# Sums of scaled keys by adding transfers, and a seventh split key tile, in a convolved attention on one core

### What does this kernel compute?

```python
Q = (query @ Wq.T + bq).reshape(b, s, h, dh).transpose(0, 2, 1, 3)   # 16 heads of 8, s = 2048
K = (query @ Wk.T + bk).reshape(b, s, h, dh).transpose(0, 2, 1, 3)
scores = jnp.einsum('bhqd,bhkd->bhqk', Q, K) / np.sqrt(dh)
x = scores.transpose(0, 2, 1, 3).reshape(b * s, h, s)
x = lax.conv_general_dilated(x, conv_w, (1,), [(1, 1)], dimension_numbers=('NCW', 'OIW', 'NCW'))
scores = (x + conv_b[None, :, None]).reshape(b, s, h, s).transpose(0, 2, 1, 3)
out = jnp.einsum('bhqk,bhkd->bqhd', softmax(scores), V).reshape(b, s, e)
```

### What does the change do?

Key tile 10 joins the key tiles whose probabilities GpSimd splits, in heads 1 to 14. For the keys of heads 2 to 15 the two sums `acc + tap` are no longer GpSimd instructions: GpSimd issues a transfer from `tap` into `acc`, 128 rows of 2048 f32, that adds to what is there, and waits for its landing at a later step; head 1 keeps its instructions. The tap products, the high keys and split 2 change places in GpSimd's order, as the diff shows.

```diff
-SPLIT, SPLIT_FIRST, HI_BY_ACT = (0, 2, 4, 6, 8, 12), (6, 8, 12), ()
+SPLIT, SPLIT_FIRST, HI_BY_ACT = (0, 2, 4, 6, 8, 10, 12), (6, 8, 12), ()
...
-POOL_STEPS = ["tap0", "tap1", "sum1", "tap2", "sum2", "khi", "dif", "klo", "values", "values_hi", "values_lo"]
+POOL_STEPS = ["tap0", "tap1", "tap2", "khi", "dif", "klo", "values", "values_hi", "values_lo"]
...
-            def tap_sum(g, t):
-
-                step(nc.gpsimd.tensor_tensor(acc, acc, tap, ALU.add), g, f"sum{t}")
+            def first_sum(t):
+
+                nc.gpsimd.tensor_tensor(acc, acc, tap, ALU.add).then_inc(first_sums, 1)
+                pool.wait_ge(first_sums, t)
+
+            def start_sum():
+
+                nc.gpsimd.dma_start(acc, tap, accum_op=ALU.add).then_inc(taps_summed, 16)
+
+            def sum_landed(g, t):
+
+                pool.wait_ge(taps_summed, 16 * (2 * (g - 2) + t))
...
                 split(h, 0)
                 if new:
                     tap_product(h + 2, 0)
-                split(h, 2)
                 if h:
                     result(h - 1)
                 if new:
                     tap_product(h + 2, 1)
+                    start_sum()
+                split(h, 2)
                 split(h, 4)
                 if new:
-                    tap_sum(h + 2, 1)
+                    sum_landed(h + 2, 1)
+                    tap_product(h + 2, 2)
+                    start_sum()
                 split(h, 6)
-                if new:
-                    tap_product(h + 2, 2)
                 split(h, 8)
                 if new:
-                    tap_sum(h + 2, 2)
+                    sum_landed(h + 2, 2)
+                    high_keys(h + 2)
                 split(h, 10)
                 if new:
-                    high_keys(h + 2)
                     pair_keys(h + 2)
                 split(h, 12)
                 split(h, 14)
```

More of the change, by code:

```diff
@@ L369, in attention @@
     first_ready, first_values_ready, pool_step = sem("first_ready"), sem("first_values_ready"), sem("pool_step")
+    first_sums, taps_summed = sem("first_sums"), sem("taps_summed")
     max_done, dif_ready, max_ready = sem("max_done"), sem("dif_ready"), sem("max_ready")
@@ L517, in first_head_keys @@
                 tap_product(1, 1)
-                tap_sum(1, 1)
+                first_sum(1)
                 tap_product(1, 2)
-                tap_sum(1, 2)
+                first_sum(2)
                 high_keys(1)
```

### What did one profiled run look like?

How to read it: one execution, slowest core, us unless ns; L and a number is a source line. 1 busy time by engine, 2 the same in 40 slices (tenths; PEclk the granted TensorE clock), 3 DMA queues, 4 the chain that set the end, 5 groups by cost and what they waited for, 6 DMA issues and landing times. The chain is left out here.

```text
span 1484.2 us, 23516 instructions
## 1 busy us (share of the span) xinstructions
PE 1418.5 (96%) x8781; PEld 662.3 (45%) x8781; DVE 1192.8 (80%) x2192; ACT 1046.7 (71%) x1202; POOL 1056.3 (71%) x514
## 2 busy tenths in 40 slices
PE   6899999999999999999999999999999499899997
PEld 3433444444444444444444444444444266565664
DVE  6788888888888888888888888888878778756464
ACT  5777777777777877777777777777767455556564
POOL 2966989888898989897988989897510034455554
PEclk9999999999999999999999999999999789999999
DMA  1000001000000001000001000002021000000000
GB/s 41 1 15 21 17 15 15 15 16 19 18 16 15 15 15 22 15 16 15 15 15 22 15 15 15 16 18 76 15 64 57 1 1 1 2 9 7 0 7 8
DMA packets 25186, 25.98 MB, mean 18 GB/s; under 512 B 12536, under 2 KB 13312, under 8 KB 25088
## 3 DMA queue, kind: packets, MB, share of 16 engines
q1 hardware_dynamic: 25088, 24.68, 7.2%
HBM read 23.50 MB, written 1.17 MB: 17 GB/s over the span
## 5 line engine op out<-in xcount | busy, mean ns | idle before, releaser
L766 DVE TENSOR_TENSOR probs<-score_pv_ps,shift 128x512 f32<-128x512 f32 x1024 | 665.1, 686 | 157.9 <-PE score_pv_ps L613 157.8
L721 ACT ACTIVATE probs<-probs,cb_all 128x1024 f32<-128x1024 f32 x512 | 587.7, 1148 | 176.8 <-DVE probs L766 173.6
L611 PE MATMUL score_pv_ps<-q_hi,kc_hi 128*128 128x512 f16 x1024 | 389.5, 380 | 1.7 <-DVE probs L766 0.9
L612 PE MATMUL score_pv_ps<-q_lo,kc_hi 128*128 128x512 f16 x1024 | 388.1, 379 | 0.0
L613 PE MATMUL score_pv_ps<-q_hi,kc_lo 128*128 128x512 f16 x1024 | 388.1, 379 | 0.0
L684 ACT ACTIVATE dif_abs<-max_ps 128x1024 f32<-128x1024 f32 x248 | 252.0, 1016 | 89.7 <-PE max_ps L569 86.8
L749 DVE CUSTOM_DVE_ANT_0 dif_abs<-max_ps,dif_abs 128x1024 f32<-128x1024 f32 x248 | 301.3, 1215 | 0.3 <-ACT dif_abs L684 0.3
L886 POOL TENSOR_TENSOR a_lo<-a,a_hi 128x512 f16<-128x512 f32 x128 | 148.0, 1163 | 124.6 <-ACT a_hi L949 117.5
L506 POOL TENSOR_TENSOR wdT_lo<-probs,wdT_hi 128x2048 f16<-128x2048 f32 x44 | 180.5, 4102 | 3.7
L611 PEld LDWEIGHTS score_pv_ps<-q_hi,kc_hi 128*128 128x128 f16 x1024 | 99.6, 97 | 180.9 <-DVE probs L766 56.1
L506 POOL TENSOR_TENSOR wuT_lo<-probs,wuT_hi 128x2048 f16<-128x2048 f32 x43 | 176.4, 4102 | 3.6
(11 more groups left out here) (204 smaller groups left out, 1721.4 us busy)
## 6 DMA issues: line engine op xcount, KB each, us to landing
shift<-shift_rows SPq DMA_DIRECT2D x60, 256.0 KB, 3.6
kc_scratch<-L_ffn_W_down SPq DMA_DIRECT2D x2, 1024.0 KB, 5.0
x<-L_attn_query SPq DMA_DIRECT2D x4, 256.0 KB, 3.8
out<-x SPq DMA_DIRECT2D x4, 256.0 KB, 2.4
shift_rows<-negmax SPq DMA_DIRECT2D x60, 2.0 KB, 1.4
taps_all<-L_attn_conv_w SPq DMA_DIRECT2D x8, 3.0 KB, 2.3
w_raw<-L_attn_Wq SPq DMA_DIRECT2D x1, 64.0 KB
w_raw<-L_attn_Wk SPq DMA_DIRECT2D x1, 64.0 KB
```

Source lines behind the costliest of these rows:

```text
L611: nc.tensor.matmul(dst, kc_hi[:, h % 3, ks], q_hi[:, qs], start=True, stop=False)
L612: nc.tensor.matmul(dst, kc_hi[:, h % 3, ks], q_lo[:, qs], start=False, stop=False)
L721: nc.scalar.activation(two, two, ACT.Exp, bias=cb_all[:, 0, h:h + 1], scale=1.0 / SQD).then_inc(exp_done, 1)
L766: nc.vector.tensor_tensor(probs[:, (h * NT + kt) % PRING, c, :], score_bank(h, s), shift[:, par, c, :], ALU.add).then_inc(sub_done, 1)
```

### How fast was the old version?

| | before |
|---|---|
| median of 3 runs | 1486.1 us (1485.75 to 1486.59) |
| profiled execution, its own time | 1485.96 us |
| its span in the profile | 1484.2 us |
| TensorE busy (matmul), whole span | 1418.5 us, 96% |
| VectorE, ScalarE, GpSimd busy | 1192.8, 1046.7, 1056.3 us |
| mean granted clock of TensorE | 0.987 of full speed |
| from 472 to 540 us (about one head): TensorE busy | 68.00 us |
| same stretch: VectorE, ScalarE, GpSimd busy | 59.24, 52.25, 60.56 us |
| same stretch: granted clock, share of the DMA engines | 1.00, 0.09 |

### What happened to the run time?

About level: a run takes 0.23% less time than it did.

The changed kernel took 1482.71 us (median of 15 runs, 1480.80 to 1483.35) against 1485.75 us (15 runs, 1483.90 to 1488.47): a ratio of 0.9977, 95% interval 0.9969 to 0.9985. It is faster, by 0.23% or 3.0 us, about half of the 6.3 us between the 1486.1 us of before and the 1479.8 us forecast. The profiled execution took 1482.9 us, its span 1481.1 us.

The account below looks back on a forecast made before the run. TensorE was taken to bound the attention heads; fourteen swaps saving about 0.46 us each, 6.4 us all on the path if GpSimd keeps up, took 1486.1 us to 1479.8 us, range 1478.0 to 1486.0.

Parts of the forecast that it names:

- The pace of TensorE: Attention heads: TensorE sets the pace, busy 68.00 of 68.00 us from 472 to 540, at full clock, never made to wait.
- The saving of a swapped tile: TensorE, heads 1 to 14: replacing one f32 probabilities-times-V tile by a split one saves about 0.46 us, fourteen 6.4 us.
- GpSimd's time: GpSimd per head: loses two 4.56 us sums, gains a split of 1.90 and 4.10; 3.1 us less before issuing transfers.
- The issue of a transfer: GpSimd in the heads: issuing two transfers is priced by no row; 1 us allowed for each.
- the 10 allowed: Adding transfers in the heads: landing may take up to 10 us, estimated from twice a plain 1 MB transfer's 5.0 us.
- the 15 at which the forecast saw the change fail: Adding transfer of 15 us: pair differences at about 534, TensorE waits 2 us in 14 heads, time near 1508 us.
- The pair differences: GpSimd in a head: done at about 529, set by split 10; TensorE wants them at tile 56 of 64, near 532.
- the experts' stage is untouched: Behind the attention heads: the experts' stage does not change; no cost was put there.
- the 0.2% at which the forecast divided its chances: Whole kernel: chance of faster by over 0.2% 0.75, within 0.2% 0.07, slower by over 0.2% 0.18.

### Why was the prediction right in its direction and wrong in its size?

- **The main cause of the measured outcome.** TensorE, which sets the pace in the attention heads, had 5.98 us less work there, since one f32 tile of probabilities times V became a cheaper split one in 14 heads. Of these 5.98 us, 2.30 were lost at the end of the attention block, where all engines meet: the drain of GpSimd, an instruction with which each engine ends the block, lasted 2.911 us in place of 0.606, since 28 transfers had been issued. With the transfers and without the seventh split the drain was 2.909 us and the kernel took 1.0017 of the time before. With two transfers in place of 28 it was 0.794 us. With a drain put earlier, where GpSimd waits for 65 us anyway, the last one was 0.610 us; in two comparisons with the kernel before, the kernel with this early drain came to 0.9966 and 0.9970 of its time, the changed one to 0.9977 and 0.9980. The intervals of these overlap, so that the gain in time is shown only roughly.
- **The pace of TensorE** was rightly read: it was busy without a gap in heads 1 to 13, before and after, and neither the transfers nor GpSimd's new order made it wait there.
- **The saving of a swapped tile** was put at 0.46 us and measured 0.43. The forecast took 0.89 us for an f32 tile, from a product that had only one, and subtracted 0.43 for a split one. The tile that went was the second f32 tile of its product, and without it the product was 0.86 us shorter. Fourteen heads gave 5.98 us where 6.4 were forecast.
- **GpSimd's time** was nearly rightly summed. The issue of a transfer and the slower start of the split behind it cost about 1.2 us (from the end of the tap product at 487.66 to the end of the first split part at 490.81, 3.15 us, less a part's usual 1.90 and the gap of 0.08 between instructions), where the forecast allowed 1. The transfers landed in 7.4 us, the slowest in 9.1, within the 10 allowed and below the 15 at which the forecast saw the change fail. The pair differences, the part of a later head's keys for which TensorE would wait first, were ready 56.9 us into the head; by the forecast 57. That GpSimd had too little room otherwise is shown by the kernel before with the seventh split alone, whose sums and order stay as they were: TensorE waited 46.0 us for the pair differences and the kernel took 1535.46 us.
- **The step that failed** is "the experts' stage is untouched", that is, that nothing behind the heads would cost time. The stage's instructions are the same, but the way into it grew from 7.75 to 10.05 us. The forecast followed GpSimd through the heads and stopped there; it put no price on a drain that grows with the transfers issued. At the block's end, unlike in the heads, GpSimd is on the path: its last sum needs TensorE's last product, so that it idles for 64.9 us before, and then every engine waits for GpSimd's drain.
- **What else is missing** between the two profiled executions is 0.4 us between the experts' first transposition and the end (0.16 and 0.24 us), where TensorE's clock was at its lower level for somewhat other parts of the work, and 0.2 us ahead of the first score product. Two executions of the same changed kernel differed by 2.35 us from the first score product on, so nothing of the change should be read from it.
- **What was luck.** 1482.71 us lies between the 1478.0 and 1486.0 us that the forecast allowed, but no term of its sum stood for the drain: the width of the range took it in. The time gained, 0.23% with an interval from 0.15 to 0.31, is also not clearly on one side of the 0.2% at which the forecast divided its chances.

### What carries over to other kernels?

Moving work from a busy GpSimd to adding transfers can free it, and here it made room for a split that alone cost 49 us. The price stands elsewhere: count the transfers that GpSimd issues between two points where it drains, and look whether the other engines wait for it there. Where it idles long before such a point, a drain of its own placed in that idle time takes the price off the path.

### What did the runs show of the hardware?

- GpSimd's drain grew with the transfers that it had issued since its last drain, by 0.08 to 0.09 us for each of 1 MB and 128 rows (0, 2 and 28 were run), even when all had landed long before: in the kernel with two transfers these had been waited for more than 1000 us earlier. It pays once; the drain after the early one took 0.610 us. What it does in that time no run shows, nor whether the number of transfers or their size counts.
- An adding transfer of 1 MB, 128 rows of 2048 f32 within the on-chip buffer, landed in 7.4 us, 1.5 times the 5.0 us of a plain load of 1 MB from device memory that SyncE issued. The Trainium skill, "DMA: Bandwidth & Descriptors", in its section comparing the ways to generate descriptors, says that a transfer that accumulates has to be issued from GpSimd. The trace shows the adding transfers alone on the queue of software transfers (28 times 1024 KB are its 29.36 MB); that no other engine could issue them no run shows.
- Two executions of the changed kernel differed by 2.33 us ahead of the first score product (over all traces here it began between 52.9 and 57.6 us), and by 2.35 us behind it, where TensorE's clock fell at different places on the way into the experts' stage. A change of 2 us is better read from the stretch that it acts on than from the median.
